# One decoder layer on one core: the row load of the self-attention stages moved to another step and closer to its use

### What is the reference?

```python
x = _layernorm(x + _L0_attn_ref(x, ...))       # causal, 16 heads of 32, lora_linear
# _L0_xattn_ref:
h = _mha(hidden_states, hidden_states, hidden_states, sa_wq, ...)
x = _ln(hidden_states + h, ln1_g, ln1_b)
h = _mha(x, encoder_hidden_states, encoder_hidden_states, ca_wq, ...)
x = _ln(x + h, ln2_g, ln2_b)
h = relu(x @ fc1_w + fc1_b) @ fc2_w + fc2_b
...
x = _layernorm(x + _L0_ffn_ref(x, w1, b1, w2, b2))   # bitlinear, gelu, bitlinear
```

### What was edited?

In causal and self attention the token `load` moves from step 3 to step 0: in the causal table to the end of step 0, behind `stack` and its `prep` turn, and in the self table to a place right behind `residual` (another two DMAs of 256 KB), ahead of `spill`. It now loads the batch two ahead instead of four ahead, so the loads of batches 2 and 3 leave the start-up. Cross attention keeps its own. The first self batch still goes by the causal table. The number of loads and their bytes stay as they are.

```diff
-    "causal": (("... residual stack M2 V1 v0a M3 E0 V2 v0b S0 V3",
+    "causal": (("... residual stack M2 V1 v0a M3 E0 V2 v0b load S0 V3",
...
-                 "M0 norm load E1 S1 qka M1 S2 qkb V0 V1 M2 row E0 S3 M3 S0 v0a v0b V2 spill apply V3 stack"),
+                 "M0 norm E1 S1 qka M1 S2 qkb V0 V1 M2 row E0 S3 M3 S0 v0a v0b V2 spill apply V3 stack"),
...
-    "self": (("M0 S1 residual S2 E1 qka M1 S3 qkb V0 spill V1 E0 M2 M3 row S0 V2 V3 v0a v0b stack",
+    "self": (("M0 S1 residual load S2 E1 qka M1 S3 qkb V0 spill V1 E0 M2 M3 row S0 V2 V3 v0a v0b stack",
...
-                 "S1 store load qka E1 M0 S2 M1 V0 qkb spill V1 M2 E0 S3 v0a v0b M3 S0 V2 row V3 stack"),
+                 "S1 store qka E1 M0 S2 M1 V0 qkb spill V1 M2 E0 S3 v0a v0b M3 S0 V2 row V3 stack"),
...
                 elif kind in ("load", "loadc"):
-                    at = resolve(b + (3 if layer.cross else 4))
+                    at = resolve(b + (3 if layer.cross else 2))
...
             yield from causal.unit(0)
-            yield from loads(2)
             yield from causal.unit(1)
...
             yield from spread(work, maxima)
-            yield from loads(3)
             for g in range(causal.ROW_AHEAD):
```

### What did one profiled run look like?

The page is one execution under the profiler, slowest core; times in us unless marked ns, Lnnn a source line. Parts: engine busy times, 40 slices in busy tenths (PEclk is TensorE's granted clock), DMA queues, the critical chain, the costliest instruction groups (busy, mean ns, idle before and its releaser), DMA issues.

```text
span 3285.4 us, 88047 instructions
## 1 busy us (share of the span) xinstructions
PE 3033.9 (92%) x35152; PEld 2410.1 (73%) x35152; DVE 2597.7 (79%) x4750; ACT 2041.6 (62%) x4650; POOL 1261.4 (38%) x1140
## 2 busy tenths in 40 slices
PE   7999999998999869999999999999889999999996
PEld 4988888987889747787777778777766556565562
DVE  4787788888889858999999999999856666666666
ACT  2665566666778637777777777777754535444352
POOL 0454421136665743444444343443123223232222
PEclk9999999998999989999999999999989999999998
DMA  4566654446654555555665655564341121212212
GB/s 119 168 193 218 191 174 148 141 128 190 176 170 144 159 120 124 140 147 127 144 136 129 136 133 139 138 139 108 121 161 37 52 55 46 52 45 52 55 39 48
DMA packets 447335, 405.93 MB, mean 124 GB/s; under 512 B 272497, under 2 KB 354545, under 8 KB 445777
## 3 DMA queue, kind: packets, MB, share of 16 engines
q1 hardware_dynamic: 446672, 400.04, 45.5%
q10 hardware_dynamic: 256, 0.26, 0.0%
HBM read 239.98 MB, written 109.52 MB: 106 GB/s over the span
## 4 chain that ended last, share of the span: by engine, by line
PE 48%; DVE 19%; DMA 14%; ACT 8%; SPq 4%; issue 4%; POOL 2%; ACTq 0%; POOLq 0%; DVEq 0%
PE at_ps L765 20%; PE at_ps L1424 4%; PE at_ps L907 4%; DVE at_p L991 4%; DVE at_mx_cross L984 4%; PE at_ps L887 4%; PE at_ps L850 4%; DMA self_spill<-at_proj 3%; PE at_ps L1438 3%; PE at_ps L1449 3%; PE at_ps L1405 2%; ACT at_ps L941 2%; ACT at_p L940 2%; DVE at_proj L977 2%; DMA at_o_raw<-at_values 2%
## 5 line engine op out<-in xcount | busy, mean ns | idle before, releaser
L991 DVE TENSOR_TENSOR at_p<-at_ps,at_p 125x448 f16<-125x448 f32 (+1 forms) x1280 | 776.6, 616 | 146.0 <-ACT at_ps L941 139.4
L940 ACT ACTIVATE at_p<-at_ps 125x448 f16<-125x448 f32 (+1 forms) x1280 | 698.9, 546 | 284.4 <-PE at_ps L887 253.4
L941 ACT ACTIVATE at_ps<-at_ps 125x448 f32<-125x448 f32 (+1 forms) x1280 | 700.6, 547 | 0.0
L984 DVE TENSOR_REDUCE at_mx_cross<-at_ps 128x1 f32<-128x750 f32 x512 | 477.0, 932 | 27.6 <-PE at_ps L850 25.2
L1064 POOL TENSOR_TENSOR at_o_sum<-at_o_raw 128x256 f32<-128x256 f32 x192 | 121.4, 632 | 890.6 <-ACT at_o_raw L947 890.4
L887 PE MATMUL at_ps<-at_stacks 97*112 97x224 f16 (+2 forms) x1792 | 326.3, 258 | 25.6 <-DMA at_stacks<-at_mrow 24.9
L907 PE MATMUL at_ps<-at_values,at_p 112*128 112x33 f16 (+3 forms) x7168 | 317.8, 185 | 21.3 <-ACT at_o_raw L947 9.5
L907 PEld LDWEIGHTS at_ps<-at_values,at_p 112*128 112x128 f16 (+1 forms) x7168 | 282.5, 97 | 47.0 <-DVE at_p L991 18.8
L1472 ACT ACTIVATE at_masks<-at_ps,at_b_cols 128x256 f32<-128x256 f32 x224 | 107.0, 478 | 335.3 <-PE at_ps L1405 335.3
L987 DVE TENSOR_REDUCE at_mx<-at_ps 128x2 f32<-128x448 f32 x512 | 304.3, 610 | 10.5 <-PE at_ps L862 8.7
L1405 PE MATMUL at_ps<-at_xt,at_early 128*128 128x256 f16 x1792 | 302.4, 276 | 8.2 <-ACT at_w_first L1473 5.1
(11 more groups left out here) (196 smaller groups left out, 6695.5 us busy)
## 6 DMA issues: line engine op xcount, KB each, us to landing
at_x_res<-x SPq DMA_DIRECT2D x124, 256.0 KB, 3.0
cross_spill<-at_proj SPq DMA_DIRECT2D x64, 487.0 KB, 3.2
at_x_rows<-x SPq DMA_DIRECT2D x92, 256.0 KB, 3.3
at_prep<-bit SPq DMA_DIRECT2D x32, 512.0 KB, 4.6
at_early<-ctx SPq DMA_DIRECT2D x32, 512.0 KB, 5.2
at_stacks<-cross_spill SPq DMA_DIRECT2D x64, 243.5 KB, 3.6
causal_spill<-at_proj SPq DMA_DIRECT2D x64, 224.0 KB, 2.2
at_stacks<-causal_spill SPq DMA_DIRECT2D x128, 112.0 KB, 2.3
```

The source lines that it names most:

```text
L940: act.activation(mem.p_hi[0:self.KC, n % 4, :], scores, ACT.Exp, scale=EXP_SCALE)
L941: act.activation(scores, scores, ACT.Exp, scale=EXP_SCALE).then_inc(self.exp_done, 1)
L984: dve.tensor_reduce(self.mx[:, at, t, h:h + 1], mem.ps_qk[:, :, 0:self.KT // 2], AX.XY, ALU.max).then_inc(self.max_done, 1)
L991: dve.tensor_tensor(mem.p_lo[0:self.KC, n % 4, :], mem.ps_st[0:self.KC, self.st_bank(b, g, n), 0:2 * T], mem.p_hi[0:self.KC, n % 4, :], AL ...
```

### What were the times without the change?

| | before |
|---|---|
| median of three runs | 3287.42 us (3287.18 to 3287.72) |
| profiled execution, its own time | 3287.18 us |
| its span in the profile | 3285.4 us |
| TensorE matmuls busy | 3033.9 us (92%) |
| VectorE busy | 2597.7 us (79%) |
| ScalarE busy | 2041.6 us (62%) |
| GpSimd busy | 1261.4 us (38%) |
| DMA, moved and mean rate | 405.93 MB, 124 GB/s |

### What was predicted before the run?

TensorE was taken to set the causal stage's pace, SyncE's spill round trips the self stage's. Causal 10 us plus self 3 less start-up 2 gave +11 us, taken as +8: 3295 us, range 3279 to 3311 us.

### What happened to the run time?

The kernel now needs 0.66% more time.

The changed kernel takes 1.0066 of the time before, with a 95% interval of 1.0053 to 1.0080: some 22 us more on 3282. The medians over 14 runs each are 3306.01 us after and 3281.66 us before (the three runs told of above were among its slower ones). The profiled execution after has a span of 3308.3 us. One run of one experiment, of 10519 us, is left out as a slow one.

A forecast was written before the change was run, and what follows sets the result against it.

The forecast's parts named there:

- The load's data end at 434 to 435 us: Causal stage: the moved load lands after TensorE wants its rows at 433.25 us; about 1 us in some ten batches, 10 us.
- Later causal batches, whose turn is lighter, are in time: Later causal batches: the prep turn is lighter, so the moved load should be in time; no cost put on them.
- Slack of other engines may hide some of it: Whole kernel: other engines' slack may hide some of the +11 us sum, so +8 us was taken.
- The self stage loses 1.6 us at step 0 and gains 1.3 us at step 3: Self stage's spill round trips: about 1.6 us cost, 1.3 us back a batch; +3 us over some ten batches with prep turns.
- The start-up gives back 2 us: Start-up: it loses two loads, which gives about 2 us back.
- The strongest other side: Causal load in time, self step 3 spill 1.3 us shorter in 14 batches: 3267 us, likelier 3277; over 0.2% faster, chance 0.22.
- The 8 us forecast: Whole kernel: net slowdown taken from the +11 us sum, after some is hidden by other engines' slack.

### Why was the prediction right in direction and too small in size?

The main cause: the moved load is issued behind other data that it must wait for, or ahead of a spill that must wait for it, and SyncE's queue gives neither any room. In the causal stage it stands behind 1 MB of prep data and comes up to 2.1 us late for the transposes: TensorE stands nine times, 10.7 us in all, once in each batch whose step 0 has both prep load and stores, and the stage is 12.9 us longer. With the causal part alone the kernel was 9 us (0.28%, interval 0.13 to 0.43) slower than before; with the causal load put ahead of the stack's load and the prep data, all else as changed, the waits were gone, the stage took 340.33 us against 340.12 before, and some 12 us of the 22 were back. That move makes the load earlier and takes the data ahead of it away; which of the two weighs more was not separated. A nearer load as such costs nothing: left in its old step, with only the distance cut from four batches to three, the kernel was 6 us faster than before (0.17%, interval 0.03 to 0.31). In the self stage the load's 512 KB stand ahead of a spill that SyncE waits for: alone that was 6 us (0.19%, interval 0.07 to 0.30) slower, and with the load right behind the same spill it was 10 us faster than before (0.29%, interval 0.15 to 0.43).

Point by point:

- *The load's data end at 434 to 435 us while TensorE wants them at 433.25, so it stands about 1 us in some ten batches, 10 us.* Right, the mechanism and nearly the size: nine waits of 0.4 to 2.1 us, 10.7 us, and the batch used has one of 0.76 us. It was found from one timeline: the issue before the load's place ends at 428.70 us, and a prep store issued there lands only after 5.3 us. The Trainium skill, page "DMA: Bandwidth & Descriptors", section "Queues, rings and completion order", says that each DMA engine consumes the descriptors of an issuing engine's ring in order; the trace agrees: the same two 256 KB loads land after 4.3 us in the median of the causal stretch before, and after 5.1 us behind the prep data; put ahead of them they landed after 4.1 us.
- *Later causal batches, whose turn is lighter, are in time.* Right for the changed kernel: its last wait is at 442.93 us. With the causal part alone two short waits (0.97 and 0.20 us) stood in batches whose turn only loads.
- *Slack of other engines may hide some of it.* This step failed. Nothing was hidden: the causal stretch grew by 12.9 us for 10.7 us of named waits, and with the causal part alone by 11.1 us for 8.5. TensorE was busy for 328 of its 340 us there before, so there was little idle time into which a late start could be absorbed; in the changed kernel it is also busy 2.7 us more. The timed ratio of the causal part alone, 9 us with 4 to 14, fits this but would not show it by itself.
- *The self stage loses 1.6 us at step 0 and gains 1.3 us at step 3, +3 us over ten batches.* Right in its sign, but the term was mis-sized: alone this part costs 6 us (2 to 10). Both swings of the round trips (from the issue of a spill to that of its stack, mean of twelve batches) were there and smaller than put. With the self part alone step 0's grows by 0.97 us (4.87 to 5.84) and step 3's shrinks by 0.61 us (4.00 to 3.39), some 4 us over twelve batches; in the changed kernel it is 0.62 and 0.53 us, some 1 us. How they turn into 6 us is open: with the self part alone SyncE's waits for all spills of the stage were even less in total (152.0 us against 159.5), and TensorE's for the stacks about the same (30.1 against 31.0). What was shown is that the cost goes with the order: the same load right behind the spill leaves step 0 at 4.94 us and step 3 at 3.17 us, and the kernel is 16 us faster than with the load ahead of it. Its self stage took 439.9 us, against 456.6 and 447.2 in two traces with the old self table.
- *The start-up gives back 2 us.* Not settled. Up to the 9th spill the changed kernel is 3.2 us ahead of before, the kernel with the causal part alone, which has the same start-up, 0.2 us behind, and that with the causal load ahead of the prep data 1.5 us ahead.
- *The strongest other side: the load is in time and the spill of step 3 shortens the chain by 1.3 us a batch, 3267 to 3277 us.* This change does not meet its conditions. Nearly met they are with the causal stage and the start-up left as they were and the self load right behind the spill: the rows were late once, by 0.7 us, and the kernel took 3271.92 us against 3281.69.

The 8 us forecast were thus less than half of the 22 us measured. That the forecast of 3295 us lies only 11 us under the 3306.01 is in part luck: it started from 3287.42 us, which is 5.8 us above the median of 14 runs of the kernel before. The two parts measured alone make 15 us (0.28% and 0.19%); the 0.19% that are missing to the whole lie within the uncertainty of these three ratios together (about 0.23%), and whether the parts add to each other is open. The profiled execution after also has 3.9 us more behind the self stage, which no part of the change touches: two cross batches in it took 77.9 and 77.3 us against 75.4 for the same work, at a granted clock of 0.98 against 1.00.

### What carries over to other kernels?

A load moved nearer to its use needs the data issued just ahead of it on the same queue counted into its landing: read the landing of the neighbour at the new place (here 5.3 us), not the load's own median (3.3 us). Where a queue issues in order and waits for round trips, try a bulk load right behind the transfer that the queue is about to wait for, so that neither its bytes nor its issue time stand ahead of that wait: of the three new places tried for the self load (ahead of the spill, behind it, behind the stack of step 1) it was the only one that gained. In a stage where the pacing engine is as busy as here (97%), take a new wait in full: 10.7 us of waits made the stage 12.9 us longer.

### What did the runs show that was not expected?

In the self stage time without matmuls goes with a lower granted clock, and the same 5652 matmuls then cost more. The table has the same instructions in eight traces: stretch, time without a matmul, busy, in us, and the granted clock. Each row is named by where its kernel has the load. "In step 1" is the self load behind the stack of step 1, three batches ahead, in time no different from before; "one batch nearer" has both loads in their old step, three batches ahead instead of four; "ahead of prep" is the changed kernel with the causal load put ahead of the stack and the prep data.

```
self load behind the spill      439.9   42.3   397.6   0.97
causal part alone               447.2   45.3   401.9   0.96
self load in step 1             448.7   46.7   402.0   0.96
one batch nearer                455.4   51.3   404.1   0.95
before                          456.6   49.1   407.6   0.94
self part alone                 458.1   50.2   407.9   0.94
causal load ahead of prep       462.8   51.7   411.1   0.93
changed kernel                  465.9   52.2   413.7   0.93
```

From first to last the idle time grows by 9.9 us and the busy time by 16.1 us. That is a thing seen together, not a cause shown: no run changed the one without the other. The Trainium skill, page "TensorE: Matmul & The Clock Gate", section "What's actually happening", says that the gate passes 2.4 GHz to a busy array and 1.2 GHz to one that has been idle; the traces go that way. If so, a small new wait in this stage is paid more than once, which would help to explain why the self part cost more than the balance of its two swings. The table also shows how little one trace says here: the kernel before and the one with the causal part alone have the same self table and differ by 9.5 us in this stage, so the sizes above are taken from the timed ratios. The causal stage, at 0.98 or 0.99 in all eight, repeats within 3.4 us (338.6 to 342.0) in the six traces where no wait for the rows stands in it.
